# One of two value tiles moved behind the last head's values, and its evacuation reordered

### What is the reference?

```python
q = _mxfp4_matmul(x, wq_codes, wq_scales) + bq
k = _mxfp4_matmul(x, wk_codes, wk_scales) + bk
v = _mxfp4_matmul(x, wv_codes, wv_scales) + bv
...
scores = jnp.einsum('bqhd,bkhd->bhqk', q, k) / jnp.sqrt(jnp.float32(HEAD_DIM))
attn = jax.nn.softmax(scores, axis=-1)
out = jnp.einsum('bhqk,bkhd->bqhd', attn, v).reshape(B, S, NUM_HEADS * HEAD_DIM)
return _mxfp4_matmul(out, wo_codes, wo_scales) + bo
```

### What was edited?

In front of the last head's values of a group (not of the last group) TensorE now does one value tile of the next group instead of two; the second follows behind the values. ScalarE and VectorE evacuate that first tile in front of the head's output, no longer behind it. ScalarE waits for the head's values in front of it.

```diff
@@ ScalarE, group @@
                     softmax(h, qk_split, splits)
                     if j < HG - 1:
                         qk_high(h + 1, (j + 1) % 2)
+                    elif not last:
+                        act.wait_ge(pv_done, h + 1)
+                        evac_v(gr + 1, 0)
                     evac_o(h, j)
                 if not last:
-                    for t in range(T - 2):
+                    for t in range(1, T - 2):
                         evac_v(gr + 1, t)
@@ VectorE, group @@
                     if j < HG - 1:
                         qk_low(h + 1, (j + 1) % 2)
+                    elif not last:
+                        v_low(gr + 1, 0)
                     evac_o(h, j)
                 if not last:
-                    for t in range(T - 2):
+                    for t in range(1, T - 2):
                         v_low(gr + 1, t)
@@ TensorE, group @@
                         if not last:
                             v_tile(gr + 1, 0)
-                            v_tile(gr + 1, 1)
                         else:
                             out_part(gr, 4, range(HG - 1), last)
...
                     values(h, j, first)
 
                 if not last:
-                    for t in range(2, T - 2):
+                    for t in range(1, T - 2):
                         v_tile(gr + 1, t)
```

### Where does the old version spend its time?

One profiled execution on the slowest core, in us unless ns is written; L12 is line 12 of the kernel. 1 busy time (PEld: TensorE's weight loads), 2 busy tenths in 40 slices (PEclk: granted clock), 3 DMA queues, 4 the chain that ended last, 5 costly groups with the idle time before them and its releaser, 6 DMA issues. The chain is left out here.

```text
span 1153.1 us, 21742 instructions
## 1 busy us (share of the span) xinstructions
PE 1100.1 (95%) x8140; PEld 614.0 (53%) x8140; DVE 744.3 (65%) x1331; ACT 567.6 (49%) x823; POOL 440.5 (38%) x357
## 2 busy tenths in 40 slices
PE   6899999999999999989989998998999788999998
PEld 3345555555555555544544554454455345777774
DVE  4744776777677768772762583375367787777765
ACT  6664555655565565412630461253155235777760
POOL 3001433333333335424750380084044237575531
PEclk9899999999999999999999999999999999999999
DMA  8000111111111115008990173055001126999946
GB/s 330 1 19 19 36 55 36 36 38 53 36 36 52 39 36 164 1 11 249 274 240 4 56 229 81 1 167 163 0 1 38 38 92 212 386 411 384 410 89 222
DMA packets 39941, 136.84 MB, mean 119 GB/s; under 512 B 9746, under 2 KB 10002, under 8 KB 32722
## 3 DMA queue, kind: packets, MB, share of 16 engines
q1 hardware_dynamic: 32722, 124.45, 31.8%
q0 software_dynamic: 7168, 11.69, 3.6%
HBM read 125.22 MB, written 17.04 MB: 123 GB/s over the span
## 5 line engine op out<-in xcount | busy, mean ns | idle before, releaser
L89 PE MATMUL psum<-xT_hi,split 128*128 128x512 f16 x768 | 234.6, 382 | 6.8 <-PEq L843 4.8
L409 POOL TENSOR_TENSOR ksb<-fneg,ksb 128x512 f16<-128x512 f32 x64 | 74.2, 1159 | 281.3 <-ACT ksb L465 281.3
L89 PE MATMUL psum<-xT_lo,split 128*128 128x512 f16 x384 | 146.8, 382 | 0.0
L189 POOL TENSOR_TENSOR split<-stage,split 128x512 f16<-128x512 f32 x56 | 66.3, 1211 | 204.7 <-ACT split L231 188.2
L89 PEld LDWEIGHTS psum<-xT_hi,split 128*128 128x128 f16 (+1 forms) x768 | 75.7, 99 | 97.8 <-issue 8.5
L89 PE MATMUL psum<-Wk_hi,c_hi 128*128 128x512 f16 x256 | 99.0, 387 | 10.4 <-ACT Wk_hi L441 8.8
L89 PEld LDWEIGHTS psum<-xeT,split 128*128 128x128 f16 x1536 | 88.3, 98 | 21.0 <-issue 18.9
L89 PE MATMUL psum<-Wk_hi,c_lo 128*128 128x512 f16 x256 | 98.6, 385 | 0.0
L89 PE MATMUL psum<-Wk_lo,c_hi 128*128 128x512 f16 x256 | 97.4, 385 | 0.0
L89 PE MATMUL psum<-Wv_hi,c_hi 128*128 128x512 f16 x256 | 97.0, 379 | 0.0
L89 PE MATMUL psum<-Wv_hi,c_lo 128*128 128x512 f16 x256 | 97.0, 379 | 0.0
(11 more groups left out here) (247 smaller groups left out, 2363.1 us busy)
## 6 DMA issues: line engine op xcount, KB each, us to landing
craw<-in_ctx SPq DMA_DIRECT2D x32, 512.0 KB, 3.2
w_sb<-in_w SPq DMA_DIRECT2D x16, 1024.0 KB, 11.9
stage<-in_w SPq DMA_DIRECT2D x12, 1024.0 KB, 11.4
stage<-in_qk_codes SPq DMA_DIRECT2D x16, 512.0 KB, 6.0
stage<-in_qk_scales SPq DMA_DIRECT2D x64, 128.0 KB, 6.3
w_sb<-in_w SPq DMA_DIRECT2D x16, 512.0 KB, 13.1
stage<-in_w SPq DMA_DIRECT2D x12, 512.0 KB, 12.4
stage<-in_v_codes SPq DMA_DIRECT2D x4, 1024.0 KB, 6.0
```

Of the source, the lines that this page charges most:

```text
L89: ins = pe.matmul(out, lhs(a, c), rhs(b, c), start=(k == 0), stop=(k == len(passes) - 1))
L189: ins = eng.tensor_tensor(*(ap[:, i:min(i + PIECE, flat[0].shape[1])] for ap in flat), op)
L409: pool.tensor_tensor(ksb[:, par, 1, t, :], fneg[:, t, :], ksb[:, par, 0, t, :], ALU.subtract).then_inc(k_lo, 1)
```

### How long did it take before?

| | |
|---|---|
| median of 3 runs | 1156.22 us (1154.27 to 1156.26) |
| the profiled execution | 1154.83 us, span 1153.1 us |
| TensorE matmuls busy | 1100.1 us, 95% of the span |
| VectorE busy | 744.3 us, 65% |
| ScalarE busy | 567.6 us, 49% |
| GpSimd busy | 440.5 us, 38% |

### Faster or slower?

Run time went down by 1.3%.

The changed kernel takes 1140.14 us (median of 4 runs, 1139.6 to 1140.45) against 1155.95 us (median of 4 runs, 1154.27 to 1156.26): ratio 0.9866, 95% interval 0.9849 to 0.9883. It is 15.8 us faster; 14.9 were forecast.

The account below looks back on a forecast made before the run. TensorE, busy for 95% of the span, was taken to bound the kernel. 9.8 us of waits and 5.1 us of low clock go: 1156.2 - 14.9 = 1141.3 us, 8 times in 10 between 1138.5 and 1146.5.

Parts of the forecast that it names:

- That the wait goes: At the three boundaries between head groups, TensorE's waits for a value tile's low half go, 9.8 us in all.
- That the low clock goes with the wait: Behind each of the three boundary waits, the stretch at clock 0.62 over 4.5 us goes: 3 x 1.7 = 5.1 us.
- That no new wait appears in front of the values: With one tile in front, values can start at 596.23; transposes end at 594.60, so 1.6 us of slack remain.
- The feared way to a slower kernel: Values wait for transposes, the clock falls there too, the old wait stays: 1159 us; chance of slower 0.02.
- That the gain reaches the end: Behind the attention stage TensorE keeps waiting for next to nothing, so the 14.9 us should reach the end.
- the evacuation of the head's output 1.3 us later on both engines: At the boundaries the head's output comes 1.3 us later on ScalarE and VectorE; TensorE first reads it four tiles on.

### Why was the prediction right?

The forecast was 1141.3 us, and 1140.14 was measured.

**Main cause.** At the end of each group of four heads but the last, TensorE stood still for 3.2 to 3.3 us, until ScalarE and VectorE had evacuated first the head's output and then a value tile whose PSUM bank was wanted (9.8 us in three waits). Behind each of these waits the granted clock fell to the lower level for a stretch, which cost 5.0 us more. The change takes both away. It is shown by putting the wait alone back into the changed kernel: with 9.5 us of idle time at the same places, 5.9 us of clock were lost too, and it took 1156.2 us, as the kernel before does (1155.99 beside it).

**That the wait goes: right, and both halves of the change do it.** The forecast was that one tile's matmuls (2.59 us) fill most of the wait, and that the tile evacuated in front of the head's output frees its bank about 1.5 us behind the values. Moving the tile alone left waits of 0.63 to 0.72 us, and 1143.29 us. Changing the order of evacuation alone left waits of 1.42 to 1.50 us, and 1145.19 us. The gains, 12.7 and 10.8 us, add up to far more than the 15.8 of both, because either one alone already keeps the clock up and takes the larger part of the wait. What the other then adds is the rest of the waits: 3.2 us to the tile's move, where 2.1 us of this wait and 0.6 us of shorter ones were left, and 5.1 us to the order, where it was 4.4 and 0.6.

**That the low clock goes with the wait: right, and the least certain term.** It was read from one stretch (0.62 over 4.5 us, 1.7 us) and multiplied by three, as if the other two boundaries were like the first. The windows about the three boundaries give 1.7, 1.65 and 1.65 us. By the waits alone the kernel would have been at 1155.95 - 9.8 = 1146.2 us, which 1140.14 rules out. The Trainium skill, TensorE: Matmul & The Clock Gate, "Part 1: The HAM clock gate", says that the array's clock is halved to 1.2 GHz after idleness and comes back to 2.4 GHz with sustained work. By that rule the low clock goes once TensorE no longer stands still, and the traces agree: in the kernel with the wait put back, three 128x512 matmuls from 601.43 to 602.71 took 0.427 us each at a granted clock of 0.50 (1.2 GHz), and undisturbed ones take 0.216 (2.59 us for a tile of twelve) at 1.00 (2.4 GHz). The rule as put here doesn't say how long TensorE must stand still; that waits of 0.6 to 1.5 us left the clock alone is what these runs show.

**That no new wait appears in front of the values: right.** The feared way to a slower kernel was that the softmax shows once only one tile covers it. With no tile in front at all the values waited 0.9 to 1.0 us (2.9 us in three waits, 1143.25 us in all), so one tile of 2.59 us covers it; the changed kernel's trace has no such wait.

**That the gain reaches the end: right.** Between the first and the last copy of a value tile 15.1 us went, and behind the last copy the kernel took 309.8 us before and 310.4 after. The forecast put the evacuation of the head's output 1.3 us later on both engines; it came 0.5 us later. That miss cost nothing: TensorE first reads the output behind the five value tiles that now follow the values, and no wait for it was added.

**The size.** The forecast of 14.9 us is short of the measured 15.8 by 0.9 us. The trace gives 9.8 + 5.0 = 14.8 us of causes and a span shorter by 14.7. The kernel before alone varied from 1154.27 to 1159.17 us over all its runs, so the remainder isn't worth a cause. Outside the boundaries the clock happened to lose about as much in both traced executions: it averaged 0.990 over 1153.1 us and 0.994 over 1138.4 us, a difference of 4.7 us, nearly all of which is the 5.0 us at the boundaries. The three kernels with short waits fit the sum as well. Their traces hold 2.7 us (only the tile moved), 5.0 us (only the order changed) and 3.1 us (both tiles behind the values) more of waits in the attention stage than that of the changed kernel, and they took 3.15, 5.05 and 3.11 us longer.

### What carries over to other kernels?

Price a wait of the matrix engine in two parts: the idle time, and the granted clock in the stretch behind it. Here a wait of 3.3 us cost half as much again (1.7 us of low clock), and behind waits of 1.5 us the clock stayed up: the first cut of such a wait brings more than its own length. Two remedies for one wait don't add up: either half of this change brought most of the gain (12.7 and 10.8 of 15.8 us). And where an engine waits for a buffer, look at which evacuation is urgent: here the head's output was wanted four tiles later than the bank behind it in the queue.

### What did the runs show of the hardware that was not expected?

At the boundaries the clock's answer to idle time was all or nothing in the traces. Behind waits of 0.6 to 1.5 us, nine of them in three kernels, the granted clock stayed at 1.00 each time, and so it did behind the wait of 1.8 us at the stage's start; behind waits of 3.1 to 3.3 us, six in two kernels, it fell each time.

Between these lengths the same traces show that it can go either way. Ahead of the attention stage, in code that the change doesn't touch, TensorE waits for 2.0 us until about 44.3. (Just in front of this wait stand eight float32 transposes and not a dense run of matmuls, so it is not quite the case of the boundaries.) Behind it the clock fell in three of the six traced kernels and stayed at 1.00 in the other three. First the kernel before, then the changed one:
```profile
44.30:48.00 3.70, 3.69 (x10) 1.38 (x11) 2.64 (x2) 3.34 (x3) 0.00 (x0) 0.54 0.00 0
```
```profile
44.30:48.00 3.70, 3.69 (x18) 1.69 (x19) 2.64 (x2) 3.70 (x4) 0.00 (x0) 1.00 0.00 0
```
```profile
51.20 0.39 PE L89 MATMUL psum<-xT_hi,split 128*128 128x512 f16 x1 [1.53 <-DVE fneg L614]
```
What decides it isn't shown. Such a fall needn't cost anything: 3.7 x 0.46 = 1.7 us of clock were lost in the kernel before, and the changed kernel, which lost none, instead waited 1.53 us for VectorE right behind it; at 51.42 both kernels start the same matmul. The three kernels without the low stretch have this wait, and the three with it don't.

The low stretch isn't of one length, and it begins at different points. Behind nearly the same wait (3.11 and 3.19 us) it cost 3.6 x 0.42 = 1.5 us at the first boundary of the kernel with the wait put back, and 7.0 x 0.43 = 3.0 us at the third. In the kernel before, the first matmuls behind the first wait still went at full pace (that wait ended at 603.54, and the clock averaged 1.00 up to 604.20 and 0.53 over the 3.6 us behind), while at the third boundary they were slow from the first one on (1.03 us for a pair, against 0.59):
```profile
603.50:604.20 0.70, 0.66 (x4) 0.31 (x4) 0.58 (x1) 0.00 (x0) 0.00 (x0) 1.00 0.97 354
604.20:607.80 3.60, 3.60 (x10) 1.32 (x9) 0.00 (x0) 0.00 (x0) 0.00 (x0) 0.53 0.24 91
```
```profile
802.84 1.03 PE L89 MATMUL psum<-split,xT_hi 128*128 128x512 f16 x2 [3.31 <-DVE v_g_lo L1120]
```
The runs' times spread with the clock. The kernel with the wait put back took 1151.31 to 1153.26 us in its three fastest runs, at a mean granted clock of 0.991 to 0.993, and 1157.01 to 1158.29 us in its three slowest, at 0.985 to 0.987; the changed kernel stayed within 0.9 us (1139.6 to 1140.45) at 0.994 to 0.996. So it may be that the clock doesn't fall behind every such wait in every execution; only one execution of each kernel was traced, so that isn't shown.
